# Routing of a chunk moved one step earlier, router logits moved to VectorE, norm factors of six chunks to ScalarE, the first tile list and the last chunk's work cut into pieces

**Trace summary.** The page is one execution under the profiler, slowest core; times in us unless marked ns, Lnnn a source line. Parts: engine busy times, 40 slices in busy tenths (PEclk is TensorE's granted clock), DMA queues, the critical chain, the costliest instruction groups (busy, mean ns, idle before and its releaser), DMA issues.

```text
span 184.7 us, 3972 instructions
## 1 busy us (share of the span) xinstructions
PE 147.1 (80%) x885; PEld 133.0 (72%) x885; DVE 129.3 (70%) x555; ACT 115.2 (62%) x379; POOL 108.0 (58%) x134
## 2 busy tenths in 40 slices
PE   2769999999999999774159999999999999961000
PEld 2659999999999999773148878888888888830000
DVE  3943555989989898959793898777777777884000
ACT  2301377588888888776093753877778777789000
POOL 5502101414587879777579762487768768786740
PEclk9999999999999999995555999999999999998555
DMA  5959999589999892736268672677755111122300
GB/s 192 223 153 313 342 246 354 202 194 242 216 322 244 306 243 88 174 87 145 82 189 228 189 256 69 184 222 223 222 162 137 60 69 58 44 81 85 108 12 0
DMA packets 20794, 32.17 MB, mean 174 GB/s; under 512 B 3103, under 2 KB 15649, under 8 KB 20772
## 3 DMA queue, kind: packets, MB, share of 16 engines
q1 hardware_dynamic: 14992, 18.31, 33.2%
q0 software_dynamic: 4560, 12.62, 24.2%
q10 hardware_dynamic: 1220, 1.00, 2.9%
HBM read 18.11 MB, written 10.53 MB: 155 GB/s over the span
## 4 chain that ended last, share of the span: by engine, by line
PE 50%; DVE 15%; POOL 13%; issue 11%; DMA 4%; ACT 3%; POOLq 1%; SPq 0%; DVEq 0%; ACTq 0%
PE ps L1074 17%; PE ps L962 13%; PE ps L1066 8%; POOL sorted_rows L467 6%; PE ps L1054 4%; POOL out L510 3%; DMA wz<-in_wdbc 2%; PE ps L1061 2%; POOL rstd L452 2%; DVE x1p L629 2%; DVE stats L636 2%; DVE wz_hi L562 1%; DMA out<-fout,token 1%; PE ps L967 1%; ACT rows L322 1%
## 5 line engine op out<-in xcount | busy, mean ns | idle before, releaser
L510 POOL DMA_INDIRECT out<-fout,token x39 | 38.4, 984 | 17.9 <-issue 8.0
L1074 PE MATMUL ps<-w_gu,fxt 128*128 x156 | 42.0, 393 | 0.2 <-ACT fxt L362 0.2
L467 POOL DMA_INDIRECT sorted_rows<-rows,dest x32 | 33.7, 1054 | 13.2 <-issue 9.8
L1074 PEld LDWEIGHTS ps<-w_gu,fxt 128*128 128x128 f32 x156 | 30.4, 197 | 4.7 <-issue 0.6
L373 ACT ACTIVATE silu_g<-ps,fr 128x128 f32<-128x128 f32 x39 | 14.3, 367 | 19.5 <-PE ps L1074 19.3
L1066 PE MATMUL ps<-w_dn,hidt 128*128 x78 | 24.5, 396 | 1.1 <-ACT hidt L368 1.1
L303 ACT ACTIVATE az<-ps 128x256 f32<-128x256 f32 x32 | 12.0, 380 | 21.3 <-PE ps L967 21.3
L906 DVE SCALAR_TENSOR_TENSOR hid<-ps,fr,silu_g 128x128 f32<-128x128 f32 x39 | 13.6, 350 | 13.9 <-ACT silu_g L373 13.7
L388 ACT ACTIVATE fout<-x2p,fnm,frs 128x256 f32<-128x256 f32 x39 | 22.5, 588 | 0.0
L962 PE MATMUL ps<-wz_hi,xh 128*128 128x306 f32 x64 | 16.3, 337 | 0.7 <-DVE wz_lo L563 0.7
L322 ACT ACTIVATE rows<-x1p,nmr,rstd 128x256 f32<-128x256 f32 x32 | 16.6, 594 | 0.0
(11 more groups left out here) (162 smaller groups left out, 360.5 us busy)
## 6 DMA issues: line engine op xcount, KB each, us to landing
fr<-sorted_rows SPq DMA_DIRECT2D x39, 129.0 KB, 2.8
xts<-in_xt SPq DMA_DIRECT2D x8, 512.0 KB, 7.0
xbo<-in_x SPq DMA_DIRECT2D x8, 512.0 KB, 7.1
xbo<-bo_rows POOLq DMA_DIRECT2D x8, 512.0 KB, 6.8
w_gu<-in_wgu SPq DMA_DIRECT2D x8, 256.0 KB, 5.4
sorted_rows<-empty_row SPq DMA_DIRECT2D x8, 129.0 KB
w_dn<-in_wdn SPq DMA_DIRECT2D x8, 128.0 KB, 5.9
out<-fout,token POOLq DMA_INDIRECT x39, 2.4
```

The lines of the kernel that those rows point to most:

```text
L467: pool.indirect_dma_start(sorted_rows[:, :], bass.IndirectOffsetOnAxis(dest[:, k.slot, b:b + 1], axis=0), rows[:, k.slot, b, :], None).the ...
L510: pool.indirect_dma_start(out[:, :], bass.IndirectOffsetOnAxis(token[:, half, i:i + 1], axis=0), fout[:, old % RO, :], None, bounds_check= ...
L1074: mm = pe.matmul(ps[:, h, 0:2 * F], fxt[:, cur % RT, kc, :], w_gu[:, bass.ds(experts[cur], 1), kc, :].rearrange("p a n -> p (a n)"), start ...
```

**Timings so far.**

- time, median of 3 runs (lowest, highest): 185.6 us (184.66, 185.88)
- the profiled execution: its own time, its span: 186.44 us, 184.7 us
- TensorE busy: 147.1 us (80%)
- VectorE busy: 129.3 us (70%)
- ScalarE busy: 115.2 us (62%)
- GpSimd busy: 108.0 us (58%)
- shares of the chain that ended last: TensorE 50%, VectorE 15%, GpSimd 13%, issue 11%

**Computes.**

```python
delta = softplus(x @ Wd + bd);  dbar = mean(delta, -1)
Bt, Ct = x @ Wb + bb, x @ Wc + bc               # 16 states
h[t] = h[t-1] * (1 - dbar) + dbar * Bt * sigmoid(mean(A, 0))
y = sum(h * Ct, -1) * x
x = layernorm(x + y @ Wo + bo)

logits = x @ gate_w.T;  sel = argmax(logits);  rw = sigmoid(max(logits))
for e in range(8):
    xs = x * (rw * (sel == e))[:, None]
    out += (xs @ w_up[e].T) * silu(xs @ w_gate[e].T) @ w_down[e].T
x = layernorm(x + out)
```

**Change tried.** Routing of a chunk (its logits, first maximum, one-hot and ranks) is done in the step of its residual instead of one step later, and its places and its scatter one step later instead of two. The logits are formed by VectorE instead of GpSimd. The norm factor (variance to the power -1/2) of chunks 0 to 5 is made by ScalarE as Ln and Exp instead of GpSimd's power; chunks 6 and 7 keep the power. ScalarE's normalizations stand singly among its other work. The first list is made in 12 parts among the operations of step 5 instead of in one piece after step 6. TensorE, ScalarE and VectorE leave the ring one step sooner, and the rest (the last chunk's scan, residual, statistics and routing, and the next to last one's places) is done in pieces between the first expert tiles. PSUM banks of the second stage are moved so that banks still used by the last chunk stay free; the turned rows now have one bank instead of two.

```diff
+    POW = CH - 2
...
-            return ps[:, 5 + n % 2, 0:D]
+            return ps[:, 6 - n % 2, 0:D]
+
+        def gu_slot(n):
+            return ps[:, 1 + n % 2, 0:2 * F]
...
+            def rstd_of(k):
+                act.wait_ge(var_ready, k.n + 1)
+                wait(act, rw_t_ready, k.n - 1)
+                act.activation(var_ln[:, k.slot, :], var_eps[:, k.slot, :], ACT.Ln).then_inc(ln_ready, 1)
+                act.wait_ge(ln_ready, k.n + 1)
+                act.activation(rstd[:, k.slot, :], var_ln[:, k.slot, :], ACT.Exp, scale=-0.5).then_inc(rstd_ready, 1)
...
             def step(k):
                 f, ff, p1 = k.plus(1), k.plus(2), k.plus(-1)
+                front, back = f.within(0, CH), p1.within(0, CH)
+                if back:
+                    rstd_of(p1)
                 if k.within(0, CH):
-                    act.wait_ge(bcd_ready, k.n + 1)
-                    act.activation(bcd[:, k.slot, :, :], ps[0:Q, 6, 0:3 * P].rearrange("q (a t) -> q a t", a=3), ACT.Copy)\
-                       .then_inc(bcd_copied, 1)
-                if f.within(0, CH):
+                    copy_bcd(k)
+                if front:
                     exp_z(f, 0)
                     absolute_z(f, 1)
+                if back:
+                    router_exp(p1)
+                    normalize(p1, [0])
+                if front:
                     log_z(f, 0)
+                if back:
+                    normalize(p1, [1])
+                if front:
                     exp_z(f, 1)
+                if back:
+                    normalize(p1, [2])
+                if front:
                     log_z(f, 1)
+                if back:
+                    normalize(p1, [3])
                 if ff.within(0, CH):
                     absolute_z(ff, 0)
-                if p1.within(0, CH):
-                    router_exp(p1)
-                    normalize(p1)
...
-            final = Step(0, CH - 1, R1)
+            last, last_1 = Step(0, CH - 1, R1), Step(0, CH - 2, R1)
             for t in range(-1, last_step):
                 ffn_step(t)
-                if t in (1, 2):
-                    normalize(final, range((t - 1) * NB // 2, t * NB // 2))
+                if t == -1:
+                    copy_bcd(last)
+                elif t == 0:
+                    normalize(last_1, [0, 1])
+                elif t == 1:
+                    normalize(last_1, [2, 3])
+                elif t == 4:
+                    normalize(last, [0, 1])
+                elif t == 5:
+                    normalize(last, [2, 3])
...
 
             def scatter(k, batches=range(NB)):
-                pool.wait_ge(norm_ready, (k.n + 1) * NB)
                 pool.wait_ge(rw_ready, k.n + 1)
                 pool.wait_ge(token_ready, k.n + 1)
                 pool.wait_ge(dest_ready, k.n + 1)
                 for b in batches:
+                    pool.wait_ge(norm_ready, k.n * NB + b + 1)
                     pool.indirect_dma_start(sorted_rows[:, :], bass.IndirectOffsetOnAxis(dest[:, k.slot, b:b + 1], axis=0),
                                             rows[:, k.slot, b, :], None).then_inc(rows_scattered[k.slot], 16)
 
+            def router_power(k):
+                pool.wait_ge(rw_t_ready, k.n + 1)
+                pool.wait_ge(rw_1_ready, k.n - 1)
+                pool.tensor_tensor(rw_e[:, k.slot, :], euler[:, :], rw_t[:, k.slot, :], ALU.pow).then_inc(rw_pow_ready, 1)
+
             def step(k):
-                f, ff, p1, p2 = k.plus(1), k.plus(2), k.plus(-1), k.plus(-2)
+                f, p1 = k.plus(1), k.plus(-1)
+                add_bo(f)
                 if p1.within(0, CH):
-                    rstd_of(p1)
-                if on_idle_pool(ff):
-                    split_lo(ff)
-                add_bo(f)
-                logits_of_products(k)
-                if p2.within(0, CH):
-                    scatter(p2)
+                    scatter(p1)
 
             for n in range(-1, CH - 1):
                 step(Step(0, n, R1))
 
-            last, last_1, last_2 = (Step(0, CH - 1 - i, R1) for i in range(3))
+            last, last_1 = Step(0, CH - 1, R1), Step(0, CH - 2, R1)
             rstd_of(last_1)
-            scatter(last_2, range(0, 1))
-            logits_of_products(last)
-            scatter(last_2, range(1, NB))
+            pool.wait_ge(euler_ready, 1)
+            router_power(last_1)
+            scatter(last_1, [0, 1])
             rstd_of(last)
-            scatter(last_1, range(0, 1))
-            pool.wait_ge(euler_ready, 1)
-            pool.wait_ge(rw_t_ready, CH)
-            pool.wait_ge(rw_1_ready, CH - 2)
-            pool.tensor_tensor(rw_e[:, last.slot, :], euler[:, :], rw_t[:, last.slot, :], ALU.pow).then_inc(rw_pow_ready, 1)
-            scatter(last_1, range(1, NB))
+            scatter(last_1, [2, 3])
+            router_power(last)
             scatter(last)
...
-            def residual_stats(k):
+            def logits_of_products(k):
                 dve.wait_ge(s_copied, k.n + 1)
-                dve.wait_ge(bo_added[k.n % RX], 16 * (k.n // RX + 1))
-                wait(dve, norm_ready, (k.n - 1) * NB)
-                routing = route(k.plus(-1)) if k.plus(-1).within(0, CH) else [lambda: None] * NB
-                for b in range(NB):
-
-                    dve.wait_ge(wo_ready, k.n * NB + b // 2 * 2 + 2)
-                    dve.scalar_tensor_tensor(x1p[:, k.slot, b, :], ps[:, 2 + 2 * k.slot + b // 2, b % 2 * D:(b % 2 + 1) * D],
-                                             s_tok[:, k.slot, b:b + 1], xbo[:, k.n % RX, b, :], ALU.mult, ALU.add).then_inc(x1p_ready, 1)
-                    if b == 0 and k.plus(-1).within(0, CH):
-                        route_logit(k.plus(-1))
-                    routing[b]()
+                dve.wait_ge(z_copied, (k.n + 1) * 2)
+                wait(dve, logits_ready, k.n)
+                dve.tensor_tensor(lg1[:, k.slot, :, :], zs[:, k.slot, :, 2 * N + E:2 * N + 2 * E], per_expert(s_tok[:, k.slot, :]), ALU.mult).then_inc(lg1_ready, 1)
+
+            def logits_sum(k):
+                dve.wait_ge(lg1_ready, k.n + 1)
+                wait(dve, cand_ready, k.n - 1)
+                dve.tensor_tensor(logits[:, k.slot, :, :], lg1[:, k.slot, :, :], zs[:, k.slot, :, 2 * N:2 * N + E], ALU.add).then_inc(logits_ready, 1)
+
+            def residual(k, b):
+                if b == 0:
+                    dve.wait_ge(s_copied, k.n + 1)
+                    dve.wait_ge(bo_added[k.n % RX], 16 * (k.n // RX + 1))
+                    wait(dve, norm_ready, (k.n - 1) * NB)
+                dve.wait_ge(wo_ready, k.n * NB + b // 2 * 2 + 2)
+                dve.scalar_tensor_tensor(x1p[:, k.slot, b, :], ps[:, 2 + 2 * k.slot + b // 2, b % 2 * D:(b % 2 + 1) * D],
+                                         s_tok[:, k.slot, b:b + 1], xbo[:, k.n % RX, b, :], ALU.mult, ALU.add).then_inc(x1p_ready, 1)
+
+            def residual_and_route(k):
+                logits_of_products(k)
+                residual(k, 0)
+                logits_sum(k)
+                residual(k, 1)
+                route_top(k)
+                residual(k, 2)
+                route_cand(k)
+                residual(k, 3)
+                route_first(k)
+
+            def statistics(k, listing):
                 for b in range(NB):
                     dve.wait_ge(x1p_ready, k.n * NB + b + 1)
                     dve.bn_stats(stats[:, k.slot, b, :], x1p[:, k.slot, b, :]).then_inc(stats_ready, 1)
+                    listing(8 + b)
+                    if b == 0:
+                        route_pick(k)
+                    elif b == 2:
+                        route_onehot(k)
...
+            def wait_rstd(k):
+                if k.n >= POW:
+                    dve.wait_ge(rstd_pow_ready, k.n - POW + 1)
+                else:
+                    dve.wait_ge(rstd_ready, k.n + 1)
...
+            def list_full_tiles(part):
+
+                if part == 0:
+                    dve.wait_ge(ranks_ready, CUT)
+                    dve.tensor_copy(tiles_i[:, :], ps[:, 7, ENDS:ENDS + E]).then_inc(list_step, 1)
+                else:
+                    dve.wait_ge(list_step, part)
+                if part == 1:
+                    dve.tensor_scalar(tiles_i[:, :], tiles_i[:, :], P.bit_length() - 1, None, ALU.logical_shift_right).then_inc(list_step, 1)
+                elif part == 2:
+                    dve.tensor_copy(tiles_f[:, :], tiles_i[:, :]).then_inc(list_step, 1)
...
+                elif part == 10:
+                    dve.tensor_scalar(source[:, 0:NA], source_f[:, 0:NA], float(E * REGION), None, ALU.min).then_inc(source_ready, 1)
+                    dve.reduce_sum(expert_f[:, 0:NA], past[:, 0:NA, :], X_AXIS).then_inc(list_step, 1)
+                elif part == 11:
+                    dve.tensor_scalar(expert[:, 0:NA], expert_f[:, 0:NA], float(E - 1), None, ALU.min).then_inc(expert_ready, 1)
...
-                f, ff, p1, p2 = k.plus(1), k.plus(2), k.plus(-1), k.plus(-2)
```

(207 more changed lines are left out.)

26 lines of the change are left out of this document (12 added, 14 removed).

**Outcome.** The edit cost 1.4% of the run time.

The changed kernel takes 188.44 us (median of 4 runs, 188.17 to 188.97) against 185.54 us, a ratio of 1.0136 with a 95% interval of 1.0091 to 1.0181. It is slower by 2.9 us, where 2.8 us less was forecast. The profiled execution took 188.56 us with a span of 186.8 us; the one of the kernel before took 186.44 us, 0.9 us above that kernel's median, so the two profiles lie only 2.1 us apart. GpSimd is busy 97.3 us instead of 108.0, VectorE 130.2 instead of 129.3, TensorE 147.0 instead of 147.1.

A forecast was written before the change was run, and what follows sets the result against it. The prediction took VectorE as the limit in the first stage's steps and put the gain between the stages. It summed -8.5 + 4.5 + 1.2 = -2.8 us to 182.8 us, range 179.8 to 186.0.

The forecast's parts named there:

- VectorE will be full in the first tiles: Tiles 0 to 6: with chunk 7's work on VectorE, 19 us instead of 14.7, so 4.5 us given back.
- Nothing changes behind them: Steady expert tiles and the tail, after the first tiles: no change in time.
- the way to a slower kernel: Tile 13: if VectorE is slow, TensorE waits 4 to 5 us, ending near 187.5 us; slower overall given 0.17.
- The steps: First stage: steps no shorter, about 1.2 us more over the stage, as VectorE gets two logits operations a chunk.
- The gap: Between the stages, last product with C before the drain to first gate-up product: the latter about 8.5 us sooner.

**Why the prediction was wrong.**

The forecast was 182.8 us, 2.8 us less than before; the kernel took 188.44 us, 2.9 us more. The forecast was a sum: longer steps in the first stage, a much shorter gap between the stages, part of that given back in the first expert tiles, nothing behind them. Each term has a stretch in the profiles. Its ends are the product with C of chunk 6 (the matmul that gives a chunk's scan output; chunk 6 is the next to last), the first gate-up product of the second stage, and the silu of tiles 7, 12 and 38, the last. Differences from the kernel before, in us:

| stretch | forecast | changed kernel | two pieces moved before tile 0 |
|---|---|---|---|
| up to the product with C of chunk 6 | +1.2 | +2.8 | +2.7 |
| from there to the first gate-up product | -8.5 | -8.8 | -8.3 |
| from there to tile 7's silu | +4.5 | +5.6 | +1.8 |
| tile 7's silu to tile 12's | 0 | +2.4 | +2.5 |
| tile 12's silu to tile 38's | 0 | 0.0 | +0.2 |
| sum | -2.8 | +2.0 | -1.1 |

The last column is a run in which TensorE did two pieces of work before expert tile 0 instead of behind it. The profile of the kernel before is 0.9 us above its median, which is most of what these sums lack against the medians (+2.9 us, and level for the last column).

- **The main cause of the slower kernel is the order of pieces on TensorE, which the forecast didn't read.** The ranks of chunk 6 (matmuls that place each row among those of its expert) and the turn (transpose) of chunk 7's scan inputs stand behind expert tile 0's products, and ScalarE's copy of that turn stands ahead of tile 1's copy and tile 0's silu. So ScalarE stood 4.2 us and VectorE 3.5 us, with inputs that were ready at 89.3 us. With these two pieces alone moved before tile 0 the kernel took 185.67 us, 2.8 us less than as changed and level with the kernel before (ratio 0.9993, 0.9958 to 1.0028). The Trainium skill, "PSUM — Partial Sum Buffer", section "Engine vs sequencer instructions", says that the queues of ScalarE, VectorE and GpSimd are strictly first in, first out; the trace agrees: the silu's products were done at 92.5 us, and it ran at 94.84 us, behind the copy that waited. So the order accounts for the slowdown. Without it the kernel would still not have been 2.8 us faster; the next points say why.
- **"VectorE will be full in the first tiles" failed, and its size came out near by luck.** The forecast reckoned 19 us for tiles 0 to 6 from VectorE's amount of work, where they had taken 14.7 (19 less 14.7 is 4.3, not 4.5). The stretch took 20.1 us, but VectorE was busy only 14.2 us of it. It waited 3.5 us for the ranks, 0.9 us for the turned inputs and then 1.6 us for the product with C of chunk 7, which TensorE made behind tile 1. Of the 5.6 us given back, 3.8 went with the order of the two pieces. With it mended the same stretch took 16.3 us, of which VectorE was busy 13.9; that the rest is VectorE's work is likely, but no run took that work away.
- **"Nothing changes behind them" failed: a term put at nothing was 2.4 us, the largest single error of the sum.** Tiles 7 to 12 took 10.6 us instead of 8.2, and 10.7 us with the two pieces moved. Chunk 7's router weight is ready only in the seventh of the pieces into which the last chunk's work is cut, so GpSimd's last scatter starts at 115.3 us (108.8 before); behind it wait the first norm factors of the second stage (a power on GpSimd) and the load of tile 13, issued at 118.4 us (114.2 before). The forecast named this as the way to a slower kernel, but it put 4 to 5 us at tile 13 alone and left it out of the sum. Leaving out the one power won nothing (188.43 us), since the load of tile 13, whose turn stands ahead of tile 12's products, then held tile 12. With the power left out, the router weight one piece sooner and the order of the two pieces mended, that stretch took 9.5 us and the kernel 184.38 us. What makes up the rest above 8.2 us stays open.
- **The steps cost more than reckoned: 2.8 us instead of 1.2.** The forecast priced two logits operations on VectorE, and with them back on GpSimd the stretch from the first to the seventh product with C took 1.3 us less: that price was right. But this stretch had grown by 3.5 us (51.0 to 54.6 us; the first product came 0.8 us sooner, which lies within the scatter between executions). Of the other 2.3 us, 0.7 lies in the first interval, which now holds a routing of its own, and 0.8 in the fifth; no run undid what is in them, and their cause stays open.
- **The gap was right.** From the product with C of chunk 6 to the first gate-up product took 6.1 us instead of 14.9, 8.8 us less. Since the gap began 2.8 us later, the first gate-up product came 6.0 us sooner.

One part of the change was never undone: the turned rows of the second stage have one PSUM bank instead of two. Tile 0's products began 0.60 us after ScalarE's copy of its rows had ended, with tile 1's turn between, and 0.13 us after it in the kernel before. From tile 12 on both kernels keep the same pace (42.6 us to the last silu); what the bank costs in the first tiles isn't shown.

**What to carry to other kernels.**

When work is moved into another stage as pieces, follow each piece through the orders of all engines that it passes: a short piece (here 2 us on TensorE) in the wrong place holds back whatever comes behind its consumer on the next engine. Reckoning a busy engine's work gives a lower bound for a stretch and not its length. When two waits end on one cause, taking one away can show nothing (here 188.43 us against 188.44); test them together before you call the cause innocent. And a way to a slower kernel that you can name belongs in the sum with a price, not beside it.

**What was not expected of the hardware.**

The start of the expert tiles ran at a lower TensorE clock in both kernels, and the order of the pieces set how long. In the changed kernel TensorE had been idle for 3.16 us before 90.17 us, and the granted clock of 88 to 96 us was 0.56 on average (1 is 2.4 GHz; the lower level is 1.2 GHz). The four gate-up products of tiles 0 and 1 took 1.91 us each time, against 1.03 us later, and chunk 6's ranks between them 0.99 us, against 0.59 for chunk 7's later. In the kernel before the products of these two tiles had taken 2.07 and 1.91 us, so the low clock as such is not what made the changed kernel slower. But it is part of what the mended order gave back: with the ranks and the turn moved ahead the granted clock in this window was 0.67, and tile 1's products took 1.12 us (tile 0's still 1.91):

```profile
91.04 1.91 PE L1167 MATMUL ps<-w_gu,fxt 128*128 x4
92.74 0.64 PE L1142 MATMUL ps<-ident,fr 128*128 128x128 f32 x2
93.17 1.12 PE L1167 MATMUL ps<-w_gu,fxt 128*128 x4
```
